# The last stage of a one-core kernel as one pipeline over 128 row tiles, with its rounding moved to ScalarE and its normalising to GpSimd

## The chip, the cores and the metric

One NeuronCore of a Trainium2 chip runs the whole program; the other cores are idle. The metric is the device time of one execution in microseconds (us). Three runs of the kernel before took 2500.92, 2501.05 and 2505.52 us; the median is 2501.05.

## The reference, cut to what matters

Four blocks are applied in turn to x (8 sequences of 512 rows, 512 wide, float32), each added to x: cross attention, a feed-forward block, cross attention again, and a feed-forward block with quantised operands. Only the last one is touched:

```python
def act_quant(x):
    scale = 127.0 / clip(max(abs(x), axis=-1, keepdims=True), 1e-05)
    return clip(round(x * scale), -128, 127) / scale
def weight_quant(w):
    scale = 1.0 / clip(mean(abs(w)), 1e-05)
    return clip(round(w * scale), -1, 1) / scale
h = act_quant(layernorm(x)) @ weight_quant(w1).T   # 512 -> 2048
h = depthwise_conv1d(h, conv_w) + conv_b           # 3 taps along the 512 rows of a sequence
h = silu(h)
x = x + act_quant(h) @ weight_quant(w2).T          # 2048 -> 512
```

The scale of the second act_quant is a maximum over all 2048 channels of a row, so the second product of a sequence can't start before every channel of it has been through the convolution and silu.

## The kernel before, in words

x stays in SBUF (`x_sb`, 8 x 4 tiles of 128 rows). The program is a row of stages, and between stages all engines meet. The last stage is `ffn1`, with its weights made ready by `prepare_ffn1` before it. Each engine runs its own list of instructions in order; counters (semaphores) tie them together. The order is written out by hand: a sequence is cut into 16 "rows" (tiles of 128 of the 2048 channels, times 512 positions), and each engine's `body` goes through steps n = 0 to 18, with tables such as `silu_at` and `round_at` that say in which step a piece of work is queued. Sequence 0 is the "first" body, sequences 1 to 6 are a hardware loop, 7 is the "last", and a tail finishes sequence 7.

For each row m of sequence b:
- TensorE (L1481) makes 8 products of 512 columns (4 chunks of 512 channels, for the high and the low half of x in float16) into one of FB = 4 PSUM banks.
- ScalarE (L1538) writes the middle tap, with bias, from PSUM to `yc` (a ring of 6 rows). VectorE adds the left tap (L1675) and the right tap (L1647). For the 7 rows of `by_pool`, ScalarE scales the left tap into `lb` (L1543) and GpSimd adds it (L1719), with VectorE's right tap behind it.
- ScalarE makes silu (L1534) into `y` and the absolute value (L1548) into `ab`; VectorE keeps the running maximum (L1580, L1583).

For sequence b-1, beside it: TensorE turns the maxima (L1454), VectorE makes the scales of the 512 positions (`hidden_scale`, L1595 to L1604), TensorE spreads them over all partitions (L1460) and VectorE copies them to `s_b` (L1610). GpSimd multiplies each row of `y` by `s_b` (L1711), VectorE rounds it into float16 `hq` (L1617: add 12582912, subtract it), TensorE multiplies by w2 (L1469), output tiles 0 and 1 beside the rows, 2 and 3 at the end of the body, and VectorE adds the result to x (L1633). SP's queue stores each sequence.

For sequence b+1, beside it: VectorE takes the statistics (L365, L370), GpSimd the reciprocal root (L385, L387), VectorE normalises (L1411), takes the maximum (L1414), makes the scales (L1426 to L1429); ScalarE rounds up (L1516), VectorE undoes the scale (L1572), ScalarE makes the float16 high half (L1521), GpSimd the low half (L1703), TensorE turns both (L1447), and ScalarE stores them in `xT` (L1525), at the end of the body. `xT` and `y` exist once (a row of the next sequence overwrites a row of `y` when `hq_done` allows).

## Time and profile before

| | us |
|---|---|
| median of three runs | 2501.05 |
| the profiled execution, its own time | 2503.45 |
| its span in the profile | 2501.7 |
| prepare_ffn1 and quantising x of sequence 0 | 1909.5 to 1955.2 |
| first product of ffn1 | 1960.45 |
| one pass of the loop (sequence b's rows) | 65.7 |
| last product with w1 ends | 2452.6 |
| last addition to x ends | 2496.8 |

Times are from the start of the span. "Busy" is the time in which at least one instruction of the engine runs. Two instructions of one engine that follow each other overlap by some 0.1 us in the records, so a sum of single durations is a little over the busy time. The idle time of an engine is shown with what released it.

### The profile page before, as it was taken

How to read it: one execution, taken by the hardware profiler on the slowest of the kernel's cores; microseconds unless marked ns; L12 is line 12 of the kernel's file. 1: busy time of each engine (PE TensorE's matmuls, PEld its weight loads, DVE VectorE, ACT ScalarE, POOL GpSimd, SP SyncE). 2: the span in 40 equal slices, each digit the busy share in tenths (PEclk: the TensorE clock that was granted, in tenths of full speed). 3: DMA queues.
4: the chain of work that ended last, by engine and by line, in shares of the span. 5: the costliest groups of instructions: out<-in, count | busy, mean ns of one | idle time of the engine just before them, and what ended most of it. 6: DMA issues, size and time to landing. Idle time of an engine off the chain costs nothing. (4 is left out here: it accounts for less than half of the span.)

```text
span 2501.7 us, 35649 instructions
## 1 busy us (share of the span) xinstructions
PE 1988.6 (79%) x13832; PEld 1119.9 (45%) x13832; DVE 1680.6 (67%) x2624; ACT 1008.4 (40%) x1514; POOL 583.8 (23%) x520
## 2 busy tenths in 40 slices
PE   2699989989975799999999478888873567777786
PEld 2365655556643344444444255555552223333332
DVE  6566666666556644444443677777766799999997
ACT  2233333333324433323333233433435756666672
POOL 0122122221110011110100011111110355556562
PEclk9999999999996799999999789999997889999997
DMA  7000000000101100000000300000000000000000
GB/s 272 1 1 1 1 1 1 1 1 1 68 1 70 43 0 0 0 0 0 0 0 1 119 1 1 1 1 1 1 1 34 1 1 17 17 17 17 17 17 34
DMA packets 22261, 47.76 MB, mean 19 GB/s; under 512 B 4465, under 2 KB 4593, under 8 KB 20721
## 3 DMA queue, kind: packets, MB, share of 16 engines
q1 hardware_dynamic: 22144, 46.10, 5.0%
q8 instruction: 87, 1.43, 0.2%
q14 instruction: 30, 0.24, 0.0%
HBM read 37.71 MB, written 8.39 MB: 18 GB/s over the span
## 5 line engine op out<-in xcount | busy, mean ns | idle before, releaser
L604 PE MATMUL psum<-w_mem,work_mem 128*128 128x512 f16 x1152 | 285.1, 406 | 64.9 <-DVE work_mem L745 61.0
L792 POOL TENSOR_TENSOR work_mem<-work_mem 128x616 f32<-128x616 f32 x128 | 155.8, 1217 | 759.5 <-DVE work_mem L698 759.5
L666 ACT ACTIVATE work_mem<-psum 77x1024 f16<-77x1024 f32 x128 | 130.6, 1020 | 380.7 <-PE psum L572 380.7
L522 PE MATMUL psum<-work_mem,w_mem 128*128 128x512 f16 x1152 | 263.1, 379 | 9.9 <-DVE work_mem L730 8.2
L1481 PE MATMUL psum<-work_mem,w_mem 128*128 128x512 f16 x1024 | 252.2, 398 | 7.0 <-DVE work_mem L1647 5.7
L1126 PE MATMUL psum<-w_mem,work_mem 128*128 128x512 f16 x1024 | 232.0, 389 | 17.1 <-DVE work_mem L1187 17.1
L1112 PE MATMUL psum<-work_mem,w_mem 128*128 128x512 f16 x1024 | 241.9, 379 | 0.0
L1469 PE MATMUL psum<-w_mem 128*128 128x512 f16 x512 | 139.7, 399 | 110.0 <-DVE w_mem L1617 97.8
L703 DVE TENSOR_TENSOR work_mem<-psum,work_mem 77x1024 f16<-77x1024 f32 x128 | 155.8, 1217 | 86.7 <-ACT work_mem L666 86.2
L604 PEld LDWEIGHTS psum<-w_mem,work_mem 128*128 128x128 f16 x1152 | 115.5, 103 | 215.7 <-DVE work_mem L745 70.1
L1711 POOL TENSOR_TENSOR work_mem<-work_mem 128x512 f32<-128x512 f32 x120 | 165.1, 1401 | 120.0 <-DVE work_mem L1610 120.0
L522 PEld LDWEIGHTS psum<-work_mem,w_mem 128*128 128x128 f16 x1152 | 109.9, 98 | 129.8 <-DVE work_mem L730 8.9
L1481 PEld LDWEIGHTS psum<-work_mem,w_mem 128*128 128x128 f16 x1024 | 103.9, 102 | 139.1 <-issue 22.2
L1126 PEld LDWEIGHTS psum<-w_mem,work_mem 128*128 128x128 f16 x1024 | 101.8, 100 | 142.8 <-DVE work_mem L1187 15.8
L1195 DVE TENSOR_TENSOR work_mem<-psum,w_mem 128x512 f32<-128x512 f32 x32 | 22.1, 691 | 197.9 <-PE psum L1126 197.9
L1112 PEld LDWEIGHTS psum<-work_mem,w_mem 128*128 128x128 f16 x1024 | 100.2, 98 | 120.4 <-issue 0.2
L572 PE MATMUL psum<-id,work_mem 128*77 128x128 f32 x1024 | 136.0, 277 | 11.3 <-DVE work_mem L703 11.3
L1212 POOL TENSOR_TENSOR x_sb<-x_sb,work_mem 128x512 f32 (+1 forms) x32 | 40.5, 1266 | 442.8 <-DVE work_mem L1195 442.8
L641 ACT ACTIVATE work_mem<-psum,consts 128x512 f16<-128x512 f32 x96 | 65.9, 687 | 187.0 <-PE psum L522 187.0
L572 PEld LDWEIGHTS psum<-id,work_mem 128*77 128x77 f32 x1024 | 122.7, 150 | 34.7 <-DVE work_mem L703 14.8
L561 PE MATMUL psum<-work_mem 128*128 128x154 f16 (+1 forms) x1152 | 129.8, 259 | 9.6 <-DVE work_mem L730 9.0
L512 PE MATMUL psum<-id,work_mem 128*128 128x128 f32 x256 | 46.0, 314 | 114.4 <-DVE work_mem L403 90.4
(231 smaller groups left out, 3620.9 us busy)
## 6 DMA issues: line engine op xcount, KB each, us to landing
x_sb<-in_x SPq DMA_DIRECT2D x8, 1024.0 KB, 14.3
out_x<-x_sb SPq DMA_DIRECT2D x8, 1024.0 KB, 4.3
w_mem<-in_w_fc SPq DMA_DIRECT2D x1, 4096.0 KB, 14.7
work_mem<-in_w_proj SPq DMA_DIRECT2D x1, 4096.0 KB, 12.7
work_mem<-in_w2T SPq DMA_DIRECT2D x4, 1024.0 KB, 10.4
work_mem<-in_L_wkv SPq DMA_DIRECT2D x1, 3072.0 KB, 14.0
w_mem<-in_w1T SPq DMA_DIRECT2D x3, 1024.0 KB, 6.9
work_mem<-in_L_wq SPq DMA_DIRECT2D x1, 2048.0 KB, 7.6
```

The costliest lines, as they stand in the source:

```text
L522: last = pe.matmul(psum[:, bank(p), :], wq[:, wi, k, j * P:(j + 1) * P], xT[:, xi, k, :], start=(n == 0), stop=(n == 3 * KC - 1))
L561: last = pe.matmul(psum[:, bk, gi * HPG * NKEY:(gi + 1) * HPG * NKEY], q[:, b % 2, qi, g, t * P:(t + 1) * P], kbd[:, b % 2, ki, g, :, :].r ...
L572: last = pe.transpose(psum[0:NKEY, 2 + h // 4, (h % 4) * P:(h % 4 + 1) * P], e[:, g0 % 2, h, :], id32[:])
L604: last = pe.matmul(psum[:, bank(p), :], oT[:, t % 2, oi, c, :], wo[:, wi, c, :], start=(n == 0), stop=(n == 3 * OC - 1))
L666: act.activation(eT[0:NKEY, g0 % 2, 0].rearrange("p h n -> p (h n)"), psum[0:NKEY, 2:4, :].rearrange("p a n -> p (a n)"), ACT.Copy).then_i ...
L703: dve.tensor_tensor(eT[0:NKEY, g0 % 2, 1].rearrange("p h n -> p (h n)"), psum[0:NKEY, 2:4, :].rearrange("p a n -> p (a n)"), eT[0:NKEY, g0 ...
L792: pool.tensor_tensor(e[:, g0 % 2], e[:, g0 % 2], mx[:, g0 % 2].unsqueeze(2).to_broadcast([P, 8, NKEY]), ALU.subtract).then_inc(less, 1)
L1112: pe.matmul(bank, w["fcT"][:, n % KC, m * P:(m + 1) * P], xT[:, n // KC, n % KC, :], start=(n == 0), stop=False)
L1126: last = pe.matmul(psum[:, 6 + t % 2, :], h[:, i, m, t * P:(t + 1) * P], w["projT"][:, m, :], start=(m == 0 and i == 0), stop=(m == MH - 1 ...
L1469: ins = pe.matmul(psum[:, FB + t % 2, :], hq[:, m, t * P:(t + 1) * P], w["w2"][:, m, :], start=(m == 0), stop=(m == MH - 1))
L1481: last = pe.matmul(psum[:, m % FB, :], w["w1"][:, n % KC, m * P:(m + 1) * P], xT[:, n, :], start=(n == 0), stop=(n == 2 * KC - 1))
L1711: pool.tensor_tensor(y[:, m, :], y[:, m, :], s_b, ALU.mult).then_inc(scaled, 1)
```

## The change

Everything below is in `prepare_ffn1` and `ffn1`; the first three stages are the same.

- One list of steps g = 0 to 152 in place of bodies and a loop; row g is row g % 16 of sequence g // 16. An event of sequence b at offset n is queued in step 16 b + n on its engine. The code is unrolled.
- The scales of sequence b are made at offsets 20 to 23 (they were made at offsets 16 and 17). The rows of `y` are scaled at offsets 24 to 35, rounded at 25 to 36, multiplied by w2 at 26 to 38, and the four output tiles are added to x at 39 and 40. `y` is a ring of 26 rows, and the scaled rows go to a ring `z` of 8.
- Rounding moves from VectorE to ScalarE, two rows at once: adding 12582912 + 0x6600 in float32 leaves in the low 16 bits the float16 of 1536 + the rounded value. TensorE reads these 16 bits with a step of 4 bytes. The constant 1536 is taken off by four more products per sequence, with `colsum` (the column sums of w2, made in `prepare_ffn1` by 16 products) and a constant tile.
- Silu and the absolute value work on two rows at once; the maximum takes two rows at once into a two-row `amax`, and one more instruction folds it.
- All four output tiles have a PSUM bank of their own; the rows have FB = 3 banks; everything else (maxima, spread scales, turned x) shares one bank.
- For the pool rows VectorE's right tap comes first and GpSimd's addition last; `lb` holds one row. `by_pool` changes, still 7 rows.
- x of a sequence is quantised a sequence earlier, into an `xT` of two sequences. GpSimd normalises in place of VectorE. x is turned in float32, ScalarE stores the high half, VectorE the low half; GpSimd's subtraction is gone.
- In the tail VectorE scales the even rows and GpSimd the odd ones, as before; rounding is ScalarE's.

```diff
 prepare_ffn1
+                act.wait_ge(col_done, 1)
+                act.activation(colsum, psum[:, 0, :], ACT.Copy).then_inc(col_stored, 1)
+            def tensor(pe):
+                pe.wait_ge(rounded, 1)
+                for m in range(MH):
+                    last = pe.matmul(psum[:, 0, :], ones16, w2[:, m, :], start=(m == 0), stop=(m == MH - 1))
+                last.then_inc(col_done, 1)
...
+                dve.memset(holder16, 0.0).then_inc(rounded, 1)
+                dve.wait_ge(col_stored, 1)
 ffn1
-            silu_at = [4, 4, 5, 6, 7, 8, 9, 10, 11, 12, 13, 14, 16, 17, 17, 17]
-            round_at = [2, 2, 3, 3, 4, 5, 5, 6, 7, 7, 8, 8, 9, 10, 10, 11]
-            by_pool = [3, 4, 5, 6, 8, 12, 13]
-            STATS, TILES, ROUND_UP, DEQ, HI, LO = 1, 3, 8, 9, 10, 10
+            ZR, YR, YC, FB, OB, MISC = 8, 26, 6, 3, 3, 7
+            by_pool = [3, 4, 5, 6, 7, 8, 10]
+            X0 = 8
+            STATS, RSTD, TILES, SCALE, ROUNDS, DEQ = 3, 3, 4, 9, 10, 12
+            TURNS = [MH + n - X0 for n in (8, 10, 12, 13)]
+            silu_at = [2 * p + 3 for p in range(NP)]
+            max_at = [2 * p + 4 for p in range(NP)]
+            MAXIMA, HSCALE, SPREAD, STORE = MH + 4, MH + 5, MH + 6, MH + 7
+            f_at = [MH + 8 + 3 * r // 4 for r in range(MH)]
+            g_at = [f_at[2 * i + 1] + 1 for i in range(NP)]
+            s_at = [g_at[r // 2] + 1 + r % 2 for r in range(MH)]
+            ADD = s_at[MH - 1] + 1
+            def x_events(g, at):
+                for seq in range(1, NSEQ):
+                    for i, n in enumerate(at):
+                        if max(0, (seq - 2) * MH + X0 + n) == g:
+                            yield seq, i
+            def wait_z_free(eng, b, r):
+                if r >= ZR:
+                    eng.wait_ge(z_read, START + b * (MH - 1) + r - ZR + 1)
...
+                def first(g):
+                    if g >= FB:
+                        pe.wait_ge(conv3, START + c_at[g - FB] + 1)
...
+                def second(b, m):
+                    pe.wait_ge(hq_done, START + b * NP + m // 2 + 1)
+                    for t in range(NT):
+                        to = psum[:, OB + t, :]
+                        if m == 0:
+                            pe.matmul(to, w["minus12"], w["colsum"], start=True, stop=False)
+                        last = pe.matmul(to, z16[:, m % ZR, t * P:(t + 1) * P, 0], w["w2"][:, m, :], start=False,
+                                         stop=(m == MH - 1))
...
+                def middle(g):
+                    if g in pool_rows:
+                        i = pool_rows.index(g)
+                        if i:
+                            act.wait_ge(added, START + i)
+                        act.activation(lb[:, 0:SEQ - 1], psum[:, g % FB, 0:SEQ - 1], ACT.Copy,
+                                       scale=cw[:, m, 0:1]).then_inc(left, 1)
...
+                def activate(b, p):
+                    act.activation(y[:, r % YR:r % YR + 2, :], yc[:, r % YC:r % YC + 2, :], ACT.Silu).then_inc(silu, 1)
...
+                def right_tap(g):
+                    if g in pool_rows:
+                        dve.wait_ge(conv1, START + g + 1)
+                        dve.wait_ge(left, START + pool_rows.index(g) + 1)
...
+                for g in range(STEPS):
+                    if 1 <= g <= NSEQ * MH and g - 1 not in pool_rows:
+                        right_tap(g - 1)
...
+                        if g in pool_rows:
+                            right_tap(g)
+                        else:
+                            left_tap(g)
...
+                def add_left(g):
+                    pool.wait_ge(left, START + pool_rows.index(g) + 1)
+                    pool.wait_ge(conv3, START + c_at[g] + 1)
...
+                for g in range(STEPS):
+                    if g in pool_rows:
+                        add_left(g)
+                    for b, r in rows(g, f_at):
+                        if (b, r) in f_pool:
+                            scale_y(b, r)
+                    for seq, _ in x_events(g, [RSTD]):
+                        norm.rstds(pool, seq)
+                    for seq, t in x_events(g, [TILES + t for t in range(NT)]):
+                        normalise(pool, seq, t)
```

## Rows read from the trace of the kernel before

**Rows 1.** The page: span; busy us, share and count by engine.
```profile
span 2501.7 us, 35649 instructions
PE 1988.6 (79%) x13832; PEld 1119.9 (45%) x13832; DVE 1680.6 (67%) x2624; ACT 1008.4 (40%) x1514; POOL 583.8 (23%) x520
```

**Rows 2.** Windows: stretch, us, busy PE, PEld, DVE, ACT, POOL, clock, DMA.
```profile
1955.18:2009.37 54.19, 37.07 (x193) 17.62 (x193) 40.21 (x66) 46.41 (x73) 18.48 (x16) 0.85 0.00 1
2142.70:2208.41 65.71, 49.68 (x236) 21.72 (x237) 62.91 (x97) 41.37 (x67) 38.24 (x29) 0.95 0.04 16
```

**Rows 3.** Groups of instructions in that pass, 2142.70 to 2208.41.
```profile
L1711 POOL TENSOR_TENSOR work_mem<-work_mem 128x512 f32<-128x512 f32 x16 | 21.6, 1377 | 14.8 <-DVE work_mem L1610 14.8
L1617 DVE TENSOR_SCALAR w_mem<-work_mem 128x512 f16<-128x512 f32 x16 | 14.9, 959 | 0.0
L1538 ACT ACTIVATE work_mem<-psum,cwb 128x512 f32<-128x512 f32 x16 | 12.3, 770 | 6.6 <-PE psum L1481 6.5
L1583 DVE TENSOR_TENSOR work_mem<-work_mem 128x512 f32<-128x512 f32 x15 | 12.2, 815 | 0.9 <-ACT work_mem L1548 0.6
L1534 ACT ACTIVATE work_mem<-work_mem 128x512 f32<-128x512 f32 x16 | 9.7, 621 | 1.4 <-DVE w_mem L1617 1.4
L1703 POOL TENSOR_TENSOR work_mem<-work_mem,w_mem 128x512 f16<-128x512 f32 x4 | 5.5, 1394 | 5.8 <-ACT w_mem L1521 5.8
L1411 DVE TENSOR_SCALAR work_mem<-x_sb,w_mem 128x512 f32 x4 | 5.0, 1250 | 0.0
L1525 ACT ACTIVATE work_mem<-psum 128x1024 f16<-128x1024 f16 x4 | 3.8, 1010 | 0.0
L365 DVE BATCH_NORM_STATS2 w_mem<-x_sb 128x6 f32 x4 | 2.5, 678 | 0.0
```

**Rows 4.** The page's costliest groups: two shapes near to what is added.
```profile
L703 DVE TENSOR_TENSOR work_mem<-psum,work_mem 77x1024 f16<-77x1024 f32 x128 | 155.8, 1217 | 86.7 <-ACT work_mem L666 86.2
L1195 DVE TENSOR_TENSOR work_mem<-psum,w_mem 128x512 f32<-128x512 f32 x32 | 22.1, 691 | 197.9 <-PE psum L1126 197.9
```

**Rows 5.** Timeline of the pass: start us, us, engine, line, what.
```profile
2143.45 0.69 DVE L1595 TENSOR_REDUCE w_mem<-psum 128x4 f32<-128x512 f32 x1 [0.56 <-PE psum L1454]
...
2145.59 0.22 DVE L1604 TENSOR_SCALAR w_mem<-w_mem,consts 128x4 f32<-128x4 f32 x1
...
2148.76 4.96 POOL L1711 TENSOR_TENSOR work_mem<-work_mem 128x512 f32<-128x512 f32 x4 [14.79 <-DVE work_mem L1610]
...
2196.84 1.73 POOL L1719 TENSOR_TENSOR work_mem<-work_mem 128x511 f32<-128x511 f32 x1
...
2166.02 0.75 DVE L1617 TENSOR_SCALAR w_mem<-work_mem 128x512 f16<-128x512 f32 x2
...
2173.81 1.60 DVE L1583 TENSOR_TENSOR work_mem<-work_mem 128x512 f32<-128x512 f32 x1
2175.34 2.89 DVE L1617 TENSOR_SCALAR w_mem<-work_mem 128x512 f16<-128x512 f32 x2
...
2181.58 0.75 DVE L1647 SCALAR_TENSOR_TENSOR work_mem<-psum,cwb,work_mem 128x511 f32<-128x511 f32 x1
2182.24 0.68 DVE L1583 TENSOR_TENSOR work_mem<-work_mem 128x512 f32<-128x512 f32 x1
...
2180.63 2.93 ACT L1516 ACTIVATE work_mem<-work_mem,consts,w_mem 128x512 f32<-128x512 f32 x4 [4.49 <-DVE w_mem L1428]
```

**Rows 6.** Timeline: x of sequence 0, and TensorE's first products.
```profile
1951.21 1.12 DVE L1572 TENSOR_SCALAR work_mem<-work_mem,w_mem 128x512 f32<-128x512 f32 x2 [1.01 <-ACT work_mem L1516]
...
1960.45 13.99 PE L1481 MATMUL psum<-work_mem,w_mem 128*128 128x512 f16 x64 [1.29 <-ACT work_mem L1525]
```

**Rows 7.** Timeline: the end of the stage.
```profile
2452.47 7.07 PE L1469 MATMUL psum<-w_mem 128*128 128x512 f16 x32
...
2466.84 12.39 POOL L1711 TENSOR_TENSOR work_mem<-work_mem 128x512 f32<-128x512 f32 x8 [15.00 <-DVE work_mem L1610]
...
2495.42 1.41 DVE L1633 SCALAR_TENSOR_TENSOR x_sb<-psum,w_mem,x_sb 128x512 f32<-128x512 f32 x2 [6.96 <-PE psum L1469]
```

More of the change, by code:

```diff
@@ L1366, in ffn1 @@
[L1366 to L1368 removed]
+            ax, sx, aa, rx, hm, hs, hr = (sw.cut([NT], F32) for _ in range(7))
+            ho = sw.cut([2, NT], F32)
+            lb = sw.cut([SEQ], F32)
+            s_b, diag_s = sp.cut([SEQ], F32), sp.cut([NT, P], F32)
+            (normed, ax_done, scales, sx_done, x_up, xd_done, x_hi, fc_done, conv1, left, added, conv2,
@@ new lines, in row_of @@
+            def row_of(g):
+                return divmod(g, MH) if g < NSEQ * MH else (None, None)
+            c_order, c_at = [], {}
+            for g in range(NSEQ * MH + 1):
+                if 1 <= g and (g - 1) % MH not in by_pool:
+                    c_order.append(g - 1)
+                if g < NSEQ * MH and g % MH in by_pool:
+                    c_order.append(g)
+            for i, r in enumerate(c_order):
+                c_at[r] = i
+            pool_rows = [r for r in range(NSEQ * MH) if r % MH in by_pool]
@@ new lines, in tensor @@
+                for t in range(NT):
+                    turn_x(0, t)
+                for g in range(STEPS):
+                    if g < NSEQ * MH:
+                        first(g)
+                    for b, _ in rows(g, [MAXIMA]):
+                        maxima(b)
+                    for b, _ in rows(g, [SPREAD]):
+                        spread(b)
+                    for b, m in rows(g, s_at):
+                        second(b, m)
+                    for seq, t in x_events(g, TURNS):
+                        turn_x(seq, t)
@@ new lines, in round_y @@
+                def round_y(b, i):
+                    for r in (2 * i, 2 * i + 1):
+                        wait_scaled(act, b, r)
+                    two = z[:, 2 * i % ZR:2 * i % ZR + 2, :]
+                    act.activation(two, two, ACT.Identity,
+                                   bias=w["round16"]).then_inc(hq_done, 1)
+                round_up(0, range(NT))
+                for t in range(NT):
+                    store_x(0, t)
+                for g in range(STEPS):
+                    if g < NSEQ * MH:
+                        middle(g)
+                    for b, p in rows(g, silu_at):
+                        activate(b, p)
+                    for b, i in rows(g, g_at):
+                        round_y(b, i)
+                    for b, p in rows(g, silu_at):
+                        absolute(b, p)
+                    for seq, i in x_events(g, [ROUNDS, ROUNDS + 1]):
+                        round_up(seq, (2 * i, 2 * i + 1))
+                    for seq, t in x_events(g, TURNS):
+                        store_x(seq, t)
```

469 lines of the change are left out of this document (200 added, 269 removed).

## The prediction

> **What bounds the kernel now.** I read the page first: VectorE and TensorE are the busy engines over the whole span [rows 1], but the change touches the last stage alone, so the windows come next. One pass of the loop takes 65.71 us, and in it VectorE is busy for 62.91, TensorE for 49.68 at a granted clock of 0.95, ScalarE for 41.37, GpSimd for 38.24 [rows 2]. So VectorE is the bound, at 96%. Then the groups of that pass: of VectorE's time 14.9 us are the 16 roundings, 12.2 the running maximum, 5.0 the normalising [rows 3]. The timeline says why they are dear: two roundings in a row take 0.75 us while GpSimd is idle and 2.89 while it multiplies; a maximum takes 0.68 or 1.60 [rows 5]. GpSimd pays too: 4.96 / 4 = 1.24 us for a multiplication with VectorE out of the way, 1.73 at most, 1.38 on average [rows 3, 5]. The taps, whose first operand is in PSUM, take 0.75 whatever GpSimd does [rows 5].
>
> The Trainium skill ("SBUF — State Buffer", section "Who interferes with whom") has it that a VectorE instruction with two SBUF inputs, or in a two-port mode, and a GpSimd instruction that reads SBUF lock each other out for the whole instruction. The trace agrees: the rounding loses 1.07 us each in [rows 5], about what is left of one GpSimd instruction. By that rule the normalising that goes to GpSimd is one more holder of the lock.
>
> **VectorE, one sequence.** Removed: 14.9 + 5.0 + 12.2 [rows 3] and the copy that opened the maximum, 0.4 at the price of one rounding alone: 62.9 - 32.5 = 30.4. Added: 7 maxima two rows wide, each like the other 1024-wide instruction, 1.22 [rows 4], and the folding one at 0.68 [rows 5]: 9.2. Four differences for the low half of x, like L1195, which also has one operand in PSUM: 4 x 0.69 = 2.8 [rows 4]. Together 42.4. The taps, scales, statistics and additions to x stay as they are. What is left to lose to GpSimd: the 8 maxima, 4 dequantisings, and the small scale instructions. A maximum may lose nothing or 0.92 (1.60 - 0.68), a scalar one nothing or 1.07; with GpSimd at work in two thirds of the time I take 0.4 for some 15 of them, 6 us, bounds 0 and 15. VectorE: 48, between 42 and 57.
>
> **TensorE.** 64 products in 13.99 us are 0.219 each [rows 6]: (128 + 64 + 4) x 0.219 = 42.9; 16 float32 turns of x and 4 of the maxima take no more than a whole product each, 4.4, and the spreading about 1: 48. If the clock stays at 0.95, 51. The second product now reads weights with a step of 4 bytes. No row shows that; the weight load has 0.219 to hide in, so I take nothing, and the upper end is a load that doubles each product: 64 x 0.219 = 14 us.
>
> **ScalarE.** Goes: silu 9.7 [rows 3], the absolute at the same price 9.7, 3.8, and four copies at 0.62: 25.7. Comes: 8 silus and 8 absolutes at 1.01 (the 1024-wide L1525 [rows 3]), 16.2; 8 roundings with a bias operand, 0.73 + 0.39 (L1516 is 2.93 / 4 = 0.73 [rows 5], and the second 512 columns add 1.01 - 0.62) = 1.12, 9.0; four high halves at 0.62, 2.5. 41.4 - 25.7 + 27.7 = 43.4. **GpSimd**: 38.2 - 5.5 + 4 normalisings. No row shows one on GpSimd: from below 0.54, what is left of VectorE's 1.25 without a wait of about 0.7, from above twice the 1.73. I take 1.24, the price of its other 512-wide instruction [rows 5]: 37.7. The Trainium skill ("GPSIMD Engine Reference", section 3.1) puts a one-input loop at 1.8 cycles per element and calls elementwise work on GpSimd the wrong choice, VectorE being about twice as fast; by it one would be some 0.9 us (an estimate), 1.4 us less for four.
>
> So no engine has more than 48 to do. But the order sets a longer path, and there I part from the busy times. I walk one sequence, on VectorE's steps, with 0.1 to 0.2 us for each hand-over.
>
> **Rows 3 to 8** are all pool rows in a line, and `lb` holds one row. The circle is: VectorE's right tap of row g (0.75), GpSimd's addition (1.24), ScalarE's next left copy (0.7, a little under the 0.77 of the middle tap, which adds a bias [rows 3]), the right tap of row g + 1: 2.9 with hand-overs. In even steps a maximum (1.22) follows the right tap and holds GpSimd's addition off: 4.0. In step 5 two dequantisings (0.8, like two roundings alone) and the scales of the positions (2143.45 to 2145.81, 2.4 [rows 5]) stand ahead, with one wait of 1.24 at most and then the tap: 5.0. Between the copies of rows 3 and 4 ScalarE has silu, absolute, two roundings of x and the middle tap (1.01 + 1.01 + 1.46 + 0.77, then 0.7), which overlap by 0.1 each: 4.7. Steps 4 to 8: 4.7 + 5.0 + 4.0 + 2.9 + 4.0 = 20.6.
>
> **Steps 9 and 10.** GpSimd adds row 8 and only then scales rows 0 and 1 of `y`: 3 x 1.24 = 3.7. ScalarE rounds them (1.1), and behind the rounding in its queue stand the absolute (1.0), the middle tap and the left copy of row 10 (0.77 + 0.7), for which VectorE's right tap waits (0.75). With hand-overs 8.0, where VectorE has 4.5 of work (four taps, a low half, a maximum with its share of loss, less the overlaps).
>
> **Steps 11 to 3.** Here VectorE's own work comes last. Of its 48 us it has had 4.5 in steps 9 and 10, and in steps 4 to 8 five taps 3.8, three maxima 3.7, the dequantisings and scales 3.2, the copy of the scales 0.7 and four additions to x 2.8 (1.41 for two [rows 7]): 14.2. Left: 29.3. GpSimd in the same stretch has an addition, 13 scalings and 4 normalisings, 18 x 1.24 = 22.3, and 1.5 for the root: 23.8, or 26 at the 1.38 it pays now on average. Close behind, so the maxima of x may wait for it at times; I take 29 for the stretch.
>
> Sum: 20.6 + 8.0 + 29 = 57.6. Since the queues hold up to a step of slack and I added hand-overs at each place, I take 55 for the steady sequence against 65.7; the range of this step is 53 to 58.
>
> **The whole.** Against the span of 2501.7:
> - Column sums: 16 products behind the last rounding of w2, with nothing beside them. TensorE comes from 46 us without work, and the stretch after has a mean granted clock of 0.85 [rows 2], so some of it ran at 1.2 GHz: I take all 16 at half rate, 16 x 0.437 = 7.0 (3.5 at full), a copy 0.6, hand-overs: +7.9. x of sequence 0 through one bank: per tile a turn 0.7, a high half 0.62, a low half 0.69, hand-overs 0.4, together 2.4, four of them 9.6 from the first dequantised tile, and a slow first turn; the old way took 9.2 from 1951.21 to 1960.45 [rows 6]: +2. In step 0 VectorE now has all of x of sequence 1 ahead of its first left tap: statistics 2.5 [rows 3] and their ends 0.3, the root 1.5, four normalisings by GpSimd at 1.24 with the maxima behind them 5.7: 10.0, less the 3.6 until the first middle tap is there anyway: +6.4. The table load of ScalarE stays one.
> - Sequence 0: old 48.9 (1960.45 to 2009.37). New: no scales, no additions, 41: -7.9.
> - Sequences 1 to 7 until the last product with w1: old 2452.47 - 2009.37 = 443.1 [rows 2, 7]. New: 7 x 55 = 385, less 3 for sequence 1 (no sequence before it to scale in its first half) and 5 for the last (no x): 377: -66.1.
> - Tail: old 2496.83 - 2452.47 = 44.4 [rows 7], then 4.9 of store, both times. New: last row through taps, silu, absolute, maximum 7.6; turn, scales, spread, copy 5.1; first pair scaled and rounded 2.5; 16 rows x 4 products, 8 pairs at 1.8 = 14.5 (GpSimd's 12.39 for its 8 [rows 7] is hidden under it); three additions 2.8: 32.5: -11.9.
>
> 2501.7 + 7.9 + 2 + 6.4 - 7.9 - 66.1 - 11.9 = 2432.1. The profiled execution took 2503.45 where its span is 2501.7, and the median is 2.4 below it: 2432.1 + 1.75 - 2.4 = 2431.5, say 2432.
>
> **Rivals.**
> 1. The slack hides the circles and VectorE's own work sets the pace: 48.5 per sequence, 6.5 less for each of 7: 2432 - 45 = 2387. For it: VectorE was at 96% before in spite of GpSimd's and ScalarE's queues. Against it: `lb` of one row, which no buffer elsewhere makes up for. Chance 0.33.
> 2. GpSimd's chain takes over in steps 11 to 3: at 1.6 us an instruction it is 18 x 1.6 + 1.5 = 30 and, with the additions of rows 3 to 8 dearer by 6 x 0.36, the sequence is at 58 to 62: 2432 + 7 x 5 = 2467. For it: 1.55 on average when both compete (12.39 / 8 [rows 7]). Against it: VectorE has 27 fewer instructions that compete. Chance 0.17.
> 3. Slower: the same chain with a normalising at its upper bound of 3.5 us and everything else at the 1.73 of [rows 5]: 14 x 1.73 + 1.5 + 4 x 3.5 = 39.7 for steps 11 to 3, 20.6 + 2.9 and 8.0 + 1.5 for the others: 73, 2432 + 7 x 18 = 2558. It decides from the point where that chain passes 29 + 10 = 39 us, for 69 us / 7 = 10 us a sequence is the whole gain. Against it: all three prices have to be at their worst together. Chance 0.06, with milder forms between 2507 and 2558 in it.
> 4. The gain isn't there: something that I don't see brings the pass back to 65, say TensorE waiting with 3 banks in place of 4. First of row g waits for the right tap of g - 3; product 1.75, middle 0.77, two taps 1.5 and hand-overs are 4.5 us for three rows, far from 3 x 3.4. Time 2501. Chance 0.02.
>
> My forecast has 0.42. A measurement tells about 0.2%, 5 us, from no change: faster than 2496 0.92, within 0.02, slower 0.06. The range leaves rival 3 and part of rival 2 out and takes rival 1 in: 2385 to 2478.
>
> **What would show it.** The steady pass at 55 in the windows, VectorE busy about 48 of it, TensorE about 48 at a clock near 1. In the groups: wide maxima at 1.2 to 1.6, wide silus at 1.0, roundings on ScalarE at 1.1, and a normalising on GpSimd near 1.24. VectorE's idle time before its right tap of pool rows, released by ScalarE's left copy, should be several us per sequence, the most in step 10. Wrong if that idle time is nearly nothing (rival 1), if VectorE waits for GpSimd's normalising (rival 2), or if TensorE's second product takes more than 0.22 each.

## The result, and the profile after

The changed kernel takes 2487.36 us (median of 4 runs, 2484.34 to 2488.09) where the kernel before took 2503.28 in the same job (2500.92 to 2510.36): a ratio of 0.9932, 95% interval 0.9918 to 0.9946. It is 0.7% faster, where 2.8% was forecast, and it lies outside the forecast's range of 2385 to 2478. The page, first two lines:

```profile
span 2482.6 us, 34437 instructions
...
PE 1998.6 (81%) x13752; PEld 1129.6 (46%) x13752; DVE 1551.0 (62%) x2437; ACT 1037.8 (42%) x1419; POOL 595.5 (24%) x519
```

VectorE has 129.6 us less to do than in [rows 1], and the span is only 19.1 shorter. So the busy time left as it should, and idle time came in its place. The windows of the changed kernel (columns as in [rows 2]) show where. The first line is the start of the pipeline, the second one steady pass, from the first second-product of a sequence to the next one's. The three lines after it are the same length of work cut at ScalarE's left copies of rows 10, 3, 8 and 10, which is close to where the prediction cut its walk. The last is the tail.

```profile
1968.65:1982.00 13.35, 8.14 (x24) 2.92 (x24) 5.50 (x14) 2.33 (x3) 9.51 (x6) 0.76 0.00 1
2244.62:2305.03 60.41, 49.14 (x225) 22.73 (x226) 45.92 (x72) 44.97 (x56) 40.73 (x29) 0.92 0.05 18
...
2245.99:2276.98 30.99, 29.52 (x140) 13.62 (x139) 25.39 (x40) 24.24 (x31) 27.08 (x19) 0.98 0.00 1
2276.98:2297.07 20.09, 17.16 (x80) 8.25 (x79) 15.28 (x27) 15.29 (x21) 8.72 (x6) 0.92 0.01 2
2297.07:2306.40 9.33, 2.45 (x9) 0.88 (x8) 5.26 (x8) 5.44 (x9) 4.93 (x4) 0.77 0.30 112
...
2440.80:2477.70 36.90, 27.39 (x121) 11.74 (x118) 21.57 (x31) 17.81 (x17) 15.45 (x12) 0.95 0.08 29
```

A pass takes 60.4 us in place of 65.7 [rows 2], and no engine is busy for more than 49.1 of it. VectorE, at 96% before, is at 76%. Now the groups of that pass (busy us, mean ns, then the idle time of the engine ahead of them and what ended it):

```profile
L1552 PE MATMUL psum<-w_mem,work_mem 128*128 128x512 f16 x64 | 17.8, 401 | 4.4 <-ACT work_mem L1626 4.4
L1776 POOL TENSOR_TENSOR work_mem<-work_mem,ctxT 128x512 f32<-128x512 f32 x16 | 21.7, 1379 | 0.0
L1671 DVE SCALAR_TENSOR_TENSOR work_mem<-psum,cwb,work_mem 128x511 f32<-128x511 f32 x16 | 11.9, 747 | 3.8 <-ACT w_mem L1598 3.4
L1626 ACT ACTIVATE work_mem<-work_mem,ctxT 128x1024 f32<-128x1024 f32 x8 | 9.1, 1143 | 5.5 <-POOL work_mem L1776 5.5
L1679 DVE TENSOR_TENSOR w_mem<-w_mem,work_mem 128x1024 f32<-128x1024 f32 x7 | 8.6, 1227 | 5.2 <-ACT work_mem L1620 5.2
L1607 ACT ACTIVATE work_mem<-work_mem 128x1024 f32<-128x1024 f32 x8 | 8.4, 1049 | 0.0
L1477 POOL TENSOR_SCALAR work_mem<-x_sb,w_mem 128x512 f32<-128x512 f32 x4 | 8.3, 2072 | 0.0
L1551 PE MATMUL psum<-ctxT 128*128 128x512 f16 x5 | 3.0, 590 | 14.6 <-ACT work_mem L1626 14.6
L1482 DVE TENSOR_REDUCE w_mem<-work_mem 128x1 f32<-128x512 f32 x4 | 2.7, 684 | 3.7 <-POOL work_mem L1477 3.6
```

L1776 is GpSimd's scaling of `y`, L1626 ScalarE's rounding of a pair, L1620 (not shown) the absolute, L1607 the silu, L1679 the wide maximum, L1477 the normalising. L1551 is the product that takes off the constant, one for each output tile, and with it the first product of each group of second products; the window starts and ends at such a product, so its 14.6 us hold the wait of two passes, about 7 each. Read the releasers as one line: TensorE waits for the rounding, VectorE's maximum waits for the absolute, and the rounding waits for GpSimd's scales. The timeline at the end of the pass shows them in order:

```profile
2297.74 1.40 DVE L1724 SCALAR_TENSOR_TENSOR x_sb<-psum,w_mem,x_sb 128x512 f32<-128x512 f32 x2
...
2299.05 0.73 DVE L1671 SCALAR_TENSOR_TENSOR work_mem<-psum,cwb,work_mem 128x511 f32<-128x511 f32 x1
...
2299.93 1.26 POOL L1770 TENSOR_TENSOR work_mem<-work_mem,w_mem 128x511 f32<-128x511 f32 x1 [3.20 <-ACT work_mem L1607]
2301.15 3.71 POOL L1776 TENSOR_TENSOR work_mem<-work_mem,ctxT 128x512 f32<-128x512 f32 x3
2303.73 1.15 ACT L1626 ACTIVATE work_mem<-work_mem,ctxT 128x1024 f32<-128x1024 f32 x1 [3.89 <-POOL work_mem L1776]
2304.79 1.04 ACT L1620 ACTIVATE work_mem<-work_mem 128x1024 f32<-128x1024 f32 x1
2305.03 0.59 PE L1551 MATMUL psum<-ctxT 128*128 128x512 f16 x1 [6.88 <-ACT work_mem L1626]
2305.86 1.22 DVE L1679 TENSOR_TENSOR w_mem<-w_mem,work_mem 128x1024 f32<-128x1024 f32 x1 [4.03 <-ACT work_mem L1620]
2306.40 0.67 ACT L1598 ACTIVATE w_mem<-psum,cwb 128x511 f32<-128x511 f32 x1
2307.17 0.75 DVE L1671 SCALAR_TENSOR_TENSOR work_mem<-psum,cwb,work_mem 128x511 f32<-128x511 f32 x1
```

The addition of row 8 ends at 2301.15, GpSimd scales rows 0 and 1 until 2303.6 (two of the three at 1.24), and only then does ScalarE round them, after 3.89 us with nothing to do. Absolute, middle tap and left copy stand behind that rounding in ScalarE's queue, so VectorE stands still for 4.03 us and TensorE for 6.88. When TensorE starts again it is slow: 0.59 us for a product whose record is 0.38 long at full clock (g1 below), at a granted clock of 0.77 in the stretch, which is part of it at 1.2 GHz.

### The profile page after: what moved, and what is told of

It is laid out like the page before. It is cut to its first block and busy times, and to the rows that moved or that the text cites. A ratio compares the mean times of both kernels' runs of the same rounds, so it can differ in the third digit from the quotient of the medians.

```text
span 2482.6 us, 34437 instructions
## 1 busy us (share of the span) xinstructions
PE 1998.6 (81%) x13752; PEld 1129.6 (46%) x13752; DVE 1551.0 (62%) x2437; ACT 1037.8 (42%) x1419; POOL 595.5 (24%) x519
## 5 line engine op out<-in xcount | busy, mean ns | idle before, releaser
L606 PE MATMUL psum<-w_mem,work_mem 128*128 128x512 f16 x1152 | 286.3, 407 | 64.0 <-DVE work_mem L747 59.4
L524 PE MATMUL psum<-work_mem,w_mem 128*128 128x512 f16 x1152 | 265.7, 382 | 10.3 <-DVE work_mem L732 8.2
L1540 PE MATMUL psum<-w_mem 128*128 128x512 f16 x1024 | 254.4, 398 | 14.8 <-DVE work_mem L1671 13.3
L1128 PE MATMUL psum<-w_mem,work_mem 128*128 128x512 f16 x1024 | 232.0, 389 | 17.1 <-DVE work_mem L1189 17.1
L1114 PE MATMUL psum<-work_mem,w_mem 128*128 128x512 f16 x1024 | 241.9, 379 | 0.0
L524 PEld LDWEIGHTS psum<-work_mem,w_mem 128*128 128x128 f16 x1152 | 110.5, 98 | 131.8 <-DVE work_mem L732 8.9
L1540 PEld LDWEIGHTS psum<-w_mem 128*128 128x128 f16 x1024 | 103.1, 102 | 144.6 <-issue 20.9
L1776 POOL TENSOR_TENSOR work_mem<-work_mem,ctxT 128x512 f32<-128x512 f32 x120 | 161.3, 1370 | 13.9 <-DVE ctxT L1712 9.5
L1552 PE MATMUL psum<-w_mem,work_mem 128*128 128x512 f16 x512 | 137.7, 396 | 24.3 <-ACT work_mem L1626 24.3
L1114 PEld LDWEIGHTS psum<-work_mem,w_mem 128*128 128x128 f16 x1024 | 100.3, 98 | 120.3
L663 ACT ACTIVATE work_mem<-work_mem,consts 128x616 f32<-128x616 f32 x128 | 102.5, 800 | 84.8 <-POOL work_mem L794 84.8
## 6 DMA issues: line engine op xcount, KB each, us to landing
w_mem<-in_w_fc SPq DMA_DIRECT2D x1, 4096.0 KB, 14.6
```

Source lines behind the costliest of these rows:

```text
L524: last = pe.matmul(psum[:, bank(p), :], wq[:, wi, k, j * P:(j + 1) * P], xT[:, xi, k, :], start=(n == 0), stop=(n == 3 * KC - 1))
L606: last = pe.matmul(psum[:, bank(p), :], oT[:, t % 2, oi, c, :], wo[:, wi, c, :], start=(n == 0), stop=(n == 3 * OC - 1))
L663: act.activation(e[:, g0 % 2], e[:, g0 % 2], ACT.Exp, scale=w["sc_exp"]).then_inc(sexp, 1)
L1114: pe.matmul(bank, w["fcT"][:, n % KC, m * P:(m + 1) * P], xT[:, n // KC, n % KC, :], start=(n == 0), stop=False)
L1128: last = pe.matmul(psum[:, 6 + t % 2, :], h[:, i, m, t * P:(t + 1) * P], w["projT"][:, m, :], start=(m == 0 and i == 0), stop=(m == MH - 1 ...
L1540: last = pe.matmul(psum[:, g % FB, :], w["w1"][:, n % KC, m * P:(m + 1) * P], xT[:, b % 2, n // KC, n % KC, :], start=(n == 0), stop=(n == ...
```

## The experiments

All ratios are against the kernel before, run in the same job. "Pass" is the distance between the first second-products of two neighbouring sequences in the steady state; the changed kernel has 60.4 to 60.8, and the pass shown above is the shortest of these.

**Is it ScalarE's queue?** The one constant that says how far the rounding trails its scales:

```
-            g_at = [f_at[2 * i + 1] + 1 for i in range(NP)]
+            g_at = [f_at[2 * i + 1] + 2 for i in range(NP)]
```

The second products and the additions to x are queued relative to `g_at`, so they move a step with it.

> The changed kernel with every ScalarE rounding of a z pair, and the second products with it, one step later than its scales; nothing else is changed, GpSimd's order included. Theory A (what costs the stall at step 10 is ScalarE standing in front of the rounding while GpSimd still scales that pair, with the absolute value, the middle tap and the left copy of the same step queued behind it): the 3.9 us that ScalarE waits for GpSimd in step 10 and the 5.5 us a pass that it waits before its roundings go, TensorE's idle time before the second product falls from 6.9 to about 3, the pass falls from 60.4 to 56-57.5 us and the time to about 2462-2468 us (ratio 0.983 to 0.986). Theory B (GpSimd's own chain from the addition of row 10 to the scale of row 15 is as long as the steps it spans, so the wait only moves to the next reader, the silu or the right tap that waits for the addition): the pass stays at 59.5-60.5 and the time within 6 us of the changed kernel.

Measured: 2455.96 us, ratio 0.9809 (0.979 to 0.9827); pass 57.1. Theory A, with a time 6 us under its range. The same three stretches of its pass, and its restart:

```profile
2227.68:2260.07 32.39, 28.53 (x127) 12.31 (x125) 26.99 (x42) 24.36 (x30) 31.39 (x22) 0.95 0.09 33
2260.07:2280.68 20.61, 18.18 (x90) 8.96 (x91) 15.84 (x26) 16.15 (x21) 7.86 (x6) 1.00 0.00 2
2280.68:2285.12 4.44, 1.83 (x11) 0.93 (x10) 4.44 (x7) 4.41 (x7) 1.57 (x2) 1.00 0.00 0
```

```profile
2229.94 1.15 ACT L1626 ACTIVATE work_mem<-work_mem,ctxT 128x1024 f32<-128x1024 f32 x1 [1.58 <-POOL work_mem L1776]
2231.23 0.38 PE L1551 MATMUL psum<-ctxT 128*128 128x512 f16 x1 [0.80 <-ACT work_mem L1626]
```

Steps 9 and 10 take 4.4 us in place of 9.3, with VectorE and ScalarE busy for all of it. TensorE waits 0.80 ahead of its second products in place of 6.88 (0.6 to 2.2 in the other steady passes), and the product takes 0.38. Of the 4.9 us gained there 1.4 are lost in the first stretch and 0.5 in the second, which leaves 3.0 in this pair of passes, and some 3.5 between the usual ones (57.1 against 60.7). One step of lag in the rounding and what follows it brings 31 us, twice what the whole change brought. (f1 below moves the second products and the additions alone, and the pass hardly changes: the step that counts is the rounding's.)

The same stall attacked from GpSimd's side: rows 0 and 1 scaled before the left tap of row 8 is added, and then fewer additions.

```
-                    if g in pool_rows:
-                        add_left(g)
                     for b, r in rows(g, f_at):
                         if (b, r) in f_pool:
                             scale_y(b, r)
+                    if g in pool_rows:
+                        add_left(g)
```

> The changed kernel, with GpSimd's scalings of a step queued ahead of its addition of the left tap in that step. Order theory: in step 8 the scalings of rows 0 and 1 no longer wait for the right tap of row 8, so ScalarE's first rounding and TensorE's second product start about 3 us earlier; the stall of steps 9 and 10 falls from 8.1 to about 5, pass about 57.5, total about 2468. Rival, the left copy's circle (one row in lb) sets the pace: the addition of row 8 comes 2.5 us later, the left copy of row 10 with it, and the pass stays at 60, total 2487.

Measured: 2460.29, 0.9819 (0.9798 to 0.9841); pass 57.3 on average, as the order theory had it, and not the 60 of its rival.

```
-            by_pool = [3, 4, 5, 6, 7, 8, 10]
+            by_pool = [3, 5, 7]
```

> The changed kernel with by_pool = [3, 5, 7] in place of [3, 4, 5, 6, 7, 8, 10]: GpSimd loses four additions (5.6 us) per sequence, ScalarE four left copies, VectorE gains four left taps (3 us). Order theory: steps 4 to 8 fall from 19.4 to about 15.5 and steps 9 and 10 from 8.1 to about 5, pass about 54, total about 2443. Rival, VectorE is the bound: pass up by 3, total 2508. Rival, three PSUM banks for the first product make TensorE wait: pass unchanged at 60, total 2487.

Measured: 2446.09, 0.9765 (0.9749 to 0.9781); pass 55.6. VectorE takes four left taps back, 48.2 us busy in place of 45.9, and the pass is some 5 shorter. This is the largest gain of a single edit, 41 us, though it adds work to the fuller engine. It takes additions out of the chain of hand-overs, and it takes 2.8 us of work off GpSimd and 2.6 off ScalarE (37.9 and 42.4 busy); the run doesn't tell these apart.

The order of rounding and absolute swapped in ScalarE's step, so that the absolute doesn't wait:

> The changed kernel with ScalarE's absolute value queued ahead of its rounding in a step. Order theory: in step 9 ScalarE waits 3.9 us for GpSimd anyway, so the absolute goes into that wait and the middle tap and left copy of row 10 come 1.05 us earlier, but TensorE's restart (second product, turn, first product of row 11) hangs on the rounding and not on these: pass down by 0 to 1, total 2480 to 2487. Rival, VectorE's wait of 4.0 us for the maximum is the cost of that place: pass down by about 4, total 2460.

Measured: 2507.2, 1.0007 (0.9998 to 1.0017); pass 63 to 64.6, and TensorE waits 8.2 to 8.7. A miss. Steps 9 and 10 still take 9.4 us, for the left copy of row 10 still stands behind the rounding; the loss is in the other two stretches, 32.8 to 34.4 us in place of 31.0 to 31.6 and 20.7 in place of 19.8. The rounding, for which TensorE waits, now comes behind an absolute in every pair; that this is what costs the 3 us is read from the order and not tested by itself.

Second products two steps later, the rounding where it was:

```
-            s_at = [g_at[r // 2] + 1 + r % 2 for r in range(MH)]
+            s_at = [g_at[r // 2] + 3 + r % 2 for r in range(MH)]
```

> The changed kernel with TensorE's second product (and the additions to x) queued two steps later, offsets 28 to 40; nothing else moves. Theory 1 (TensorE's queue is in order, and its second product of row 0 stands there, waiting for GpSimd's scaling and ScalarE's rounding, ahead of the first product of the next row): the idle stretch of 7 us before it goes or falls under 2, with it the cold clock after it and VectorE's wait for the next middle tap; the pass falls from 60.4 to 54 to 56 and the total to 2445 to 2458. Theory 2 (the left copy of row 10 behind the rounding in ScalarE's queue is the cost, not TensorE's order): steps 9 and 10 stay at 8 us and the pass at 59 to 60, total 2480 to 2487. Rival, the ring of 8 rows z now blocks GpSimd's scaling: total over 2487.

Measured: 2480.54, 0.9904 (0.9887 to 0.9921); pass 60.1. Theory 2. TensorE's wait goes from 6.9 to 3.4, and its clock in the pass rises to between 0.95 and 0.97, but the pass is only some 0.6 shorter (60.1 against 60.7 on average): TensorE then waits for VectorE's additions to x, which stand behind the maximum that stands behind ScalarE.

```profile
2183.66:2215.74 32.08, 25.21 (x111) 11.25 (x112) 26.70 (x42) 24.12 (x30) 27.03 (x19) 0.95 0.09 33
...
2235.51:2243.67 8.16, 5.22 (x25) 2.08 (x23) 5.35 (x8) 5.43 (x8) 4.98 (x4) 1.00 0.00 0
```

```profile
2241.01 1.15 ACT L1626 ACTIVATE work_mem<-work_mem,ctxT 128x1024 f32<-128x1024 f32 x1 [2.73 <-POOL work_mem L1776]
...
2243.14 1.23 DVE L1679 TENSOR_TENSOR w_mem<-w_mem,work_mem 128x1024 f32<-128x1024 f32 x1 [2.74 <-ACT work_mem L1620]
2244.28 1.41 DVE L1724 SCALAR_TENSOR_TENSOR x_sb<-psum,w_mem,x_sb 128x512 f32<-128x512 f32 x2
2245.74 0.39 PE L1551 MATMUL psum<-ctxT 128*128 128x512 f16 x1 [3.39 <-DVE x_sb L1724]
```

Steps 9 and 10 (the second window) take 8.2 in place of 9.3, with TensorE at work for 5.2 of them at full clock, and steps 11 to 3 take 32.1. So neither TensorE's idle time at step 10 nor its half clock after it is what the pass pays for in this kernel; with g1, what it pays for there is ScalarE's queue.

The rounding given back to VectorE, now on pairs:

> The changed kernel with the rounding of two rows given back to VectorE (one instruction of 128x1024 float32 per pair, about 0.6 us alone and up to 1.3 more when GpSimd holds it off), first in its step after the right tap. Lock theory: VectorE gains 8 x 1.2 to 1.9 = 10 to 15 us a pass and ScalarE loses 9; with 14.5 us of idle time on VectorE now, the pass changes by 0 to 4, and the rounding of rows 0 and 1 comes no earlier, since it waits for GpSimd; total 2487 to 2515. Rival, ScalarE's queue is the cost: pass down by 2 or more, total 2470.

Measured: 2525.32, 1.0083 (1.0067 to 1.01); pass 67.9, of which VectorE has 53.6. Slower than the upper end of the lock theory (2515), and far from its rival. With everything else as it is, ScalarE was the better place for the rounding, by some 7 us a pass; how soon it was due was wrong.

**The other suspects.** The normalising back on VectorE:

```
                     for seq, t in x_events(g, [TILES + t + 1 for t in range(NT)]):
+                        normalise(dve, seq, t)
                         maximum_of_x(dve, seq, t)
...
-                    for seq, t in x_events(g, [TILES + t for t in range(NT)]):
-                        normalise(pool, seq, t)
```

> The changed kernel, with normalising x given back to VectorE (four instructions of about 0.54 us alone) in place of GpSimd (2.07 each, measured). Order theory (the pass of 60.4 us is a chain of hand-overs, of which GpSimd's queue is a part in steps 11 to 3 and 0): VectorE's waits of 3.7 us for the normalised tiles go, GpSimd is 8.3 us less busy, VectorE 3 to 5 us more; pass 58 to 59, the first left tap of the stage about 5 us earlier, total about 2468. Rival, GpSimd's throughput is the bound: pass down by the whole 8, total 2430. Rival, VectorE's work is the bound: pass up by 3 to 5, total 2510.

Measured: 2482.69, 0.9909 (0.9893 to 0.9926). None of the three theories gives it. One pass:

```profile
2118.96:2180.13 61.17, 49.63 (x225) 22.77 (x226) 48.38 (x76) 44.46 (x56) 33.19 (x25) 0.92 0.05 18
```

7.5 us off GpSimd and the pass is no shorter, so GpSimd's throughput isn't what paces it. The gain is in the start: the first second-product comes 4.6 us sooner, 1.1 of them already there at the first product. A second buffer for the left copy (`lb` of two rows, the `y` ring cut to 24 to make room):

> The changed kernel with two rows of lb in place of one (y has 24 rows in place of 26 to make room). Theory of the prediction (the circle right tap, addition, left copy paces steps 4 to 8): the circle is cut, steps 4 to 8 fall from 19.4 to 16 or 17, row 8's right tap comes as much earlier, and the pass falls by 2 to 3, total 2465 to 2473. Theory 1 alone (the stall of step 10 is GpSimd's addition of row 8 and what follows it): also 2 to 3, since all of it starts earlier. Rival, ScalarE's and VectorE's work in these steps is as long as the circle: pass down by less than 1, total over 2480.

Measured: 2475.71, 0.9887 (0.9871 to 0.9904); pass 60.3. The circle over `lb`, on which the prediction built rows 3 to 8, costs next to nothing in the steady pass: that stretch takes 19.3 to 19.6 us (once 17.9) in place of 19.8. Most of the 12 us come outside the steady passes: 6.4 are there at the first second-product, of which 2.2 are there at the first product, before any work that the edit touches.

Then the same question with the stall gone, x's maxima a further step behind the normalising:

```
-                    for seq, t in x_events(g, [TILES + t + 1 for t in range(NT)]):
+                    for seq, t in x_events(g, [TILES + t + 2 for t in range(NT)]):
```

> The changed kernel with the rounding one step later (as in g1_rounding_a_step_later, 57.1 us a pass) and x's maxima two steps behind their normalisations instead of one; x of sequence 1 stays as it is. Theory A (after the stall at step 10 the next largest term is GpSimd's normalisation of 2.08 us, for which VectorE still waits 5.0 us a pass ahead of its maxima, with the left tap of the same step behind it): the wait goes, the pass falls by 2 to 4 us to 53-55, and the time by 14 to 26 us against g1, to 2430-2442. Theory B (those waits stand in steps where VectorE would wait for the next product anyway): under 1 us a pass, 2449 to 2458.

Measured: 2455.4, 0.9803 (0.9785 to 0.9821); pass 56.2 on average against g1's 56.9. Theory B: VectorE's wait of 5.0 us for the normalising is almost all slack where it stands.

> The changed kernel with the rounding one step later and the normalisation of x on VectorE for every sequence, which with the stall in place brought nothing in the steady pass (61 us beside 60.4). Theory A (the wait of 5.0 us for GpSimd's normalisation is worth more than the 3.5 us of work that VectorE takes over): the pass falls from 57.1 to 55.5-56.5 us, and with the 4.6 us at the start the time is 2438 to 2448. Theory B (VectorE, then at 50.5 us, is full, and what it takes over it pays): the pass is 57 to 58.5, the time 2450 to 2458.

Measured: 2446.93, 0.9771 (0.9755 to 0.9787); pass 55.4. Theory A's time. Its first stretch, steps 11 to 3, and that of h1, in this order:

```profile
2220.45:2251.69 31.24, 28.84 (x132) 12.87 (x130) 30.62 (x48) 24.23 (x31) 24.12 (x18) 0.97 0.09 34
```

```profile
2226.36:2257.63 31.27, 28.40 (x127) 12.51 (x124) 27.30 (x42) 24.13 (x31) 31.19 (x22) 0.95 0.09 34
```

Both take 31.2 us. In the one VectorE is full (30.6), in the other GpSimd (31.2), and TensorE has 28.4 to 28.8 in both. That may be why none of the edits that can be cut at these marks brought the stretch below 30 us; it isn't tested by itself.

**The start.** x of sequence 1 spread over steps 0 to 15, by a table in `x_events`:

> The changed kernel with the work on x of sequence 1 (statistics, normalise, maximum, rounding, transposes) spread over steps 0 to 15 in its usual order, where the changed kernel puts the statistics and all four normalisations into step 0. Theory A (step 0 costs what the four GpSimd normalisations of 2.07 us cost, since the left tap of row 0 stands on VectorE behind the maxima that wait for them): the 13.2 us from the first product to the first left tap fall to 3-5 us, the steady pass stays at 60.4 us, and the time falls by 8 to 11 us, to about 2478 us (ratio 0.989 to 0.990). Theory B (the start is paced by the fill of the pipeline, row by row, so what leaves step 0 comes back in steps 1 to 15): less than 4 us of it stays as a gain, the time is 2483 to 2488 us.

Measured: 2481.73, 0.9909 (0.9891 to 0.9927). The first left tap comes 4.4 us after the first product in place of 13.2, but the first second-product only 3.3 us sooner. Theory B is the nearer: most of what leaves step 0 comes back in the rows behind it.

**Combined.** Three rows, scales first, second products two steps later:

> Three edits together: by_pool = [3, 5, 7], GpSimd's scalings ahead of its addition, and the second product two steps later. If the three act on the same stall (theory 1) the pass is that of TensorE's and VectorE's work with little waiting, 51 to 53, total 2415 to 2430, less than the sum of the three gains. If they act on different waits the gains add up: 41 + 27 + 30 to 40 below 2487, total about 2385. If TensorE's order isn't a cause, it lands with three pool rows alone, 2440 to 2446.

Measured: 2435.44, 0.9727 (0.9707 to 0.9748); pass 54.2. That is 52 us below the changed kernel, where the three alone bring 41, 27 and 7, and it lies between the time for one common stall (2415 to 2430) and the time in which TensorE's order is no cause (2440 to 2446). TensorE's wait ahead of its second products is down to 0.55 us.

> Five edits at once: three GpSimd rows (3, 5, 7), scales ahead of the addition in GpSimd's order, rounding one step later and second products two steps later, x's maximum two steps behind its normalisation, and x of sequence 1 spread over steps 0 to 15. Theory A (what is left over the busiest engine's work are waits at handovers that need a step more of lag): the 3.7 us a pass in which VectorE waits for GpSimd's normalisation go, VectorE and TensorE (48 us each) set the pass, 51.5-53 us, and the time is 2400-2415 us (ratio 0.960 to 0.965). Theory B (two engines at 48 us of work in a ring of three banks cannot do better than about 54 us, since each row waits in turn for the other engine): the pass stays at 53.5-54.5, and only the start is gained: 2420-2428 us.

Measured: 2433.11, 0.9716 (0.9698 to 0.9735); pass 54.0 to 58.2. Neither theory's number for the pass: the five edits together are no faster in it than the three of f2. VectorE is busy for 50.1 of 55.4 us of one. In it the wide maximum takes 1.49 us on average and GpSimd's normalising 2.59, where a pass of f2 has 1.23 and 2.08.

> The kernel of five edits with four GpSimd rows (3, 5, 7, 10) in place of three: 1.2 us a pass off VectorE, 1.4 us more on GpSimd and 1.0 us more on ScalarE. Theory A (VectorE, the fullest engine beside TensorE, sets the pass): 0.5 to 1.2 us a pass faster than with three rows, 4 to 10 us in all. Theory B (the addition of row 10 in the middle of GpSimd's row of scales is what costs a stall, wherever its readers stand): slower than with three rows by 1 to 2 us a pass, 8 to 16 us in all.

Measured: 2423.91, 0.9683 (0.9665 to 0.97), the fastest kernel of the study, 63 us below the changed kernel. Pass 53.0 to 54.6, but for one of 57.5:

```profile
2153.07:2207.29 54.22, 47.77 (x224) 22.62 (x225) 48.98 (x76) 42.77 (x53) 39.90 (x26) 0.97 0.06 20
```

Theory A: one left tap less on VectorE, and one addition more on GpSimd, is worth 9 us in all.

> The kernel of five edits (g4_combined_four_rows, 2424 us) with every second row from 3 to 11 on GpSimd (3, 5, 7, 9, 11) in place of 3, 5, 7, 10. Theory A (VectorE, 49.0 of 54.2 us busy, is what paces it): 1.2 us a pass off VectorE is 0.5 to 1.2 us a pass, 2414 to 2421. Theory B (GpSimd at 39-40 us of work, all of whose additions now stand between scales from step 8 on, makes the right tap and silu wait): 2428 to 2440.

Measured: 2438.52, 0.9734 (0.9718 to 0.9751); pass 56.4 to 58.5. Theory B: VectorE's busy time stays at 49.0, as its maxima take 10.8 us in place of 10.3, and ScalarE's silu now waits 2.6 us a pass for GpSimd's addition. Why the pass of the combined kernels varies from one sequence to the next stays open.

## Why the prediction was wrong

That a chain of hand-overs would set the pass, and no engine's work, was right, and so was the chain through steps 9 and 10. Two steps failed: the cut of the sum from 57.6 to 55 for slack that no row shows, and "here VectorE's own work comes last" in steps 11 to 3. The start and the tail were too short as well. By its own steps:

- **Busy times.** VectorE 48 forecast, 45.9 measured; TensorE 48 to 51, 49.1; ScalarE 43.4, 45.0; GpSimd 37.7, 40.7. Good to 3 us. Inside them two prices were off. The normalising on GpSimd was taken at 1.24 us "the price of its other 512-wide instruction", and it takes 2.07: that is GpSimd's 3 us. The loss of VectorE's maxima to GpSimd, taken at 0.4 each, was nothing in this pass, 8.6 / 7 = 1.23, the bare price of [rows 4], and 0.13 each in another (1.36). The silus and absolutes, taken at 1.01, took 1.05, and the rounding 1.14. The strided weights of the second product cost nothing: the weight load takes 0.10 us, and 61 products in the tail 13.52 us, 0.222 each.
- **Rows 3 to 8**: 20.6 forecast, 20.1 measured (19.8 in the other passes). But f3 shows that the circle over `lb` wasn't the reason, for with it cut the stretch is 0.2 to 0.5 us shorter (in one pass 1.9) and the pass stays. The sum was right by the length of the waits in it, not shown right by its cause.
- **Steps 9 and 10**: 8.0 forecast, 9.3 measured between the two left copies. The chain is the one that was named, link for link: addition, two scales, rounding, absolute, middle tap, left copy, right tap, and from the start of the addition (2299.93) to the end of the right tap of row 10 (2307.17 + 0.75) it took 8.0. The other 1.3 lie ahead of it, where the walk had no wait: two additions to x (1.40) stand between the left copy of row 8 and VectorE's right tap, for which GpSimd's addition waits. The sign named for this place came in another form: VectorE has no idle time before its right tap in step 10 but 4.03 us before the maximum ahead of it, which waits for the absolute in the same queue.
- **Steps 11 to 3**: 29 forecast, 31.0 measured. "Here VectorE's own work comes last" failed. VectorE is busy for 25.4 of the 31.0, where 29.3 were forecast for it, and TensorE for 29.5; in the other steady passes the stretch takes 31.5 to 31.6, with TensorE at 30.0 to 30.9. The walk added up VectorE and GpSimd for this stretch and took TensorE only as a sum over the pass; but TensorE does little in steps 9 and 10 (2.45 us of work in 9.3), so what it couldn't do there it does here, and at the restart some of it at half clock. That this backlog is what makes the stretch 2 us longer isn't shown. In f1, where TensorE has 25.2 us of work in it and waits for VectorE, it takes 32.1. In g1 and h1 GpSimd is the full engine, in h3 VectorE, and it takes 31.2 to 32.4 in their steady passes. What sets the 2 us stays open.
- **The sum of 57.6, cut to 55.** At 2.6 us a pass this is the largest single miss, some 18 us over seven sequences. "Since the queues hold up to a step of slack and I added hand-overs at each place" was no reading of a row. The pass is 60.4: 2.6 from the cut, 2.0 from steps 11 to 3, 1.3 from steps 9 and 10, less 0.5. The slack that exists is in places where the wait isn't on the circle: the normalising (h1) and the left copy (f3). At the place that counts, a rounding in the step right behind its scales, there was none: ScalarE waits 3.89 us there, and one step of lag (g1) took the pass to 57.1.
- **Start.** First product forecast at 1960.45 + 7.9 + 2 = 1970.35, measured at 1968.65: the column sums took 4.96 us in place of 7.0. Step 0 was 6.4 dearer by forecast and 10.5 by measurement: the order was the right one and the price of four normalisings wrong. The rows:

```profile
1968.65 8.15 PE L1540 MATMUL psum<-w_mem 128*128 128x512 f16 x24 [1.42 <-DVE w_mem L1649]
...
1972.93 8.29 POOL L1477 TENSOR_SCALAR work_mem<-x_sb,w_mem 128x512 f32<-128x512 f32 x4
1975.07 0.69 DVE L1482 TENSOR_REDUCE w_mem<-work_mem 128x1 f32<-128x512 f32 x1 [3.68 <-POOL work_mem L1477]
...
1981.86 0.74 DVE L1661 SCALAR_TENSOR_TENSOR work_mem<-psum,cwb,work_mem 128x511 f32<-128x511 f32 x1
```

  GpSimd's four take 8.29 us, VectorE's maxima follow them one by one, and the first left tap comes at 1981.86, 13.2 after the first product.
- **Tail.** 32.5 forecast from the last product with w1, 36.9 measured (before: 44.4 [rows 7]). The last rows and the scales took 13.8 for 12.7, the first pair 4.4 for 2.5, the products 15.9 for 14.5, the additions 2.7 for 2.8 (four of them, where the prediction writes three). The 1.9 of the first pair were missed in the order of VectorE's queue: the four additions to x of sequence 6 stand ahead of its first scale.

```profile
2453.89 0.69 DVE L1712 COPY ctxT<-psum 128x512 f32<-128x512 f32 x1 [1.23 <-issue]
2454.50 2.72 DVE L1724 SCALAR_TENSOR_TENSOR x_sb<-psum,w_mem,x_sb 128x512 f32<-128x512 f32 x4
...
2457.13 4.63 DVE L1718 TENSOR_TENSOR work_mem<-work_mem,ctxT 128x512 f32<-128x512 f32 x4
2457.85 1.15 ACT L1626 ACTIVATE work_mem<-work_mem,ctxT 128x1024 f32<-128x1024 f32 x1 [8.26 <-DVE work_mem L1718]
2459.14 0.59 PE L1551 MATMUL psum<-ctxT 128*128 128x512 f16 x1 [4.48 <-ACT work_mem L1626]
```

The account against 2432.1 of span: 1.7 less at the first product, 4.1 more in step 0, 4.4 more in the tail, and (2422.89 - 2062.35) / 6 = 60.1 a pass against 55 over the six passes between the first and the seventh group of second products, 30.5. Together 37.3 of the 50.5 missed. The other 13.2 lie in the filling of the pipeline and the end of the last sequence. From the first product to the first second-product f3 is 4.3 us shorter and e1 3.5, so some of it is waits; they weren't split further.

The likeliest rival to the forecast, that the slack hides the circles (2387), went the wrong way altogether. Rival 2 gave 2467 for a pass of 58 to 62, and the pass is in it, though not the time; its mechanism, "GpSimd's chain takes over in steps 11 to 3", isn't what ran: e1 took 7.5 us of GpSimd's work away and the pass stayed. What GpSimd is late with is one pair of scales, at one place.

The Trainium skill ("SBUF — State Buffer", section "Who interferes with whom") counts a VectorE instruction with two SBUF inputs among those that contend with GpSimd's reads. The traces agree in kind: in one pass of the changed kernel a wide maximum beside GpSimd's normalising takes 1.77 us, and that normalising 3.05, where 1.21 and 2.08 are common.

```profile
2194.41 1.77 DVE L1679 TENSOR_TENSOR w_mem<-w_mem,work_mem 128x1024 f32<-128x1024 f32 x1 [0.53 <-ACT work_mem L1620]
2195.08 3.05 POOL L1477 TENSOR_SCALAR work_mem<-x_sb,w_mem 128x512 f32<-128x512 f32 x1
```

The average of a pass doesn't follow how full VectorE is. The wide maximum takes 1.23 to 1.36 in the changed kernel, 1.45 in g1 and 1.45 to 1.61 in h1, but 1.23 in f2, with VectorE busy for 47.9 of 54.2 us. VectorE's busy time moves with it for the same instructions: 45.9 to 46.8 us in the changed kernel, 47.3 in g1, 47.1 to 48.7 in h1. Which instructions meet seems to decide it; no run varies that alone.

## What to carry to other kernels

When a change turns the bound from one engine's work into a circle over several engines' queues, add up every engine's work in every stretch between two fixed marks of the circle, TensorE's too: in steps 11 to 3 it had 29.5 us of work in 31.0, which a sum over the whole pass hides. Subtract nothing for slack that isn't found at a place. Where an in-order engine waits for a slower one, ask what stands behind that wait in its queue, and try one more step of lag for the waiting instruction: here that one constant was worth 31 us, and the whole change 16. Moving work can still be worth more: four rows fewer on GpSimd brought 41.

## What the runs showed of the hardware

- GpSimd takes 2.07 us for (x - mean) * rstd over 128 x 512 float32 with two operands per partition (8.29 / 4 at the start, with VectorE mostly idle), and 1.24 for the product of two tensors of that size (L1776: 3.71 / 3), so the form with fewer tensors to read is the dearer one. VectorE takes 0.83 on average for the same normalising in h3, and took 1.25 in [rows 3]. The Trainium skill ("GPSIMD Engine Reference", section 3.1) gives some 1.8 cycles per element as the best case of a tight loop, 0.77 us over 512 elements; the measurement is 2.7 times that.
- TensorE comes back at half clock from a wait of 6.9 us (0.59 to 0.63 a product with its neighbours) and in g1 at full clock from one of 0.80 us (0.38). In other passes of g1 it came back at 0.59 after a wait of 1.37 us and at 0.38 after one of 2.23, so the wait right before isn't all that decides it.
- A weight load that reads every second 2-byte element of its tile takes 101 ns on average (L1552), as the plain one of L1540 does, which also takes 101.
